# Vision-transformer layer on 8 cores: early hops on ScalarE's queue, two more banks for the last image's transposed scores, one step of K on ScalarE, and new orders

## The edit

- The early hops (pairs 0 and 1) are issued by ScalarE, in its own order, and no longer by SyncE. SyncE's order of loads, hops and stores is rearranged: the constants `token` and `embedding` come behind the first pixels, and loads stand ahead of hops more often.
- `low_part_of_k` (20 instructions) goes from GpSimd's `tensor_scalar` to a ScalarE activation with scale and bias.
- For the last image (n = 7, m = 1) the units u = 1 and 3 of the transposed scores go to the `SA` banks with a semaphore of their own, and wait for the last maximum or an exponential two units back instead of the exponential just before.
- The orders of all five engines are new; the first `fill` has 38 matmuls instead of 45, and other fills change in number.

```diff
-        score_t_done = sem("score_t_done")
+        score_t_done, beside_done = sem("score_t_done"), sem("beside_done")
...
+        def last_image(n, m):
+
+            return n == PAIRS - 1 and m == 1
+
+        def banks_of(n, m, u):
+
+            return SA if last_image(n, m) and u % 2 else ST
+
...
-            def hop_early(n, m):
-
-                if n == 0 and m == 0:
-                    sp.wait_ge(half_set, 1)
-                for s in range(1, SHIFTS):
-                    sp.wait_ge(early_packed[n][m][s], 1)
-                    sp.dma_start(x_pack[n % 2][ROWS * s:ROWS * (s + 1), m, 0:steps(s), :],
-                                 stage_of(m, s)[:, 0:steps(s), :]).then_inc(early_hop[n][m], 16)
-
...
-            load_tokens(); load(0, 0); load(0, 1); load_embedding(); hop_early(0, 0); load_place(); hop_early(0, 1)
-            load(1, 0); load_qkv(); load(1, 1); hop_early(1, 0); load(2, 0); load(2, 1); hop_early(1, 1); load(3, 0)
-            hop(2, 0); hop(2, 1); hop(2, 2); load(3, 1); load(4, 0); hop(3, 0); hop(3, 1); hop(3, 2); load(4, 1)
-            load_ffn(); load(5, 0); hop(4, 0); hop(4, 1); load(5, 1); hop(4, 2); hop(5, 0); load(6, 0); hop(5, 1)
-            hop(5, 2); load(6, 1); load(7, 0); hop(6, 0); load(7, 1); hop(6, 1); store(0); hop(6, 2); hop(7, 0)
-            hop(7, 1); hop(7, 2); store(2); store(1); store(3); store(5); store(4); store(6); store(7, 0); store(7, 1)
+            load(0, 0); load(0, 1); load_place(); load_embedding(); load_tokens(); load(1, 0); load_qkv(); load(1, 1)
+            load(2, 0); load(2, 1); load(3, 0); load(3, 1); hop(2, 0); hop(2, 1); hop(2, 2); load(4, 0); hop(3, 0)
+            load(4, 1); hop(3, 1); hop(3, 2); load_ffn(); load(5, 0); load(5, 1); hop(4, 0); hop(4, 1); hop(4, 2)
+            hop(5, 0); load(6, 0); load(6, 1); hop(5, 1); hop(5, 2); load(7, 0); hop(6, 0); hop(6, 1); store(0)
+            load(7, 1); hop(6, 2); hop(7, 0); store(2); hop(7, 1); hop(7, 2); store(1); store(4); store(3); store(6)
+            store(5); store(7, 0); store(7, 1)
...
-            def low_part_of_k(n, g, m=None):
-
-                at = columns(m, 1)
-                pool.wait_ge(k_raw_ready, qk_nth(n, g, m))
-                nc.gpsimd.tensor_scalar(k_lo[n % NQ][:, at, g, :], k_raw[:, g, at, :], mask_lo, max_row[g],
-                                        ALU.mult, ALU.add).then_inc(k_lo_ready, 1)
-
...
             inverse_deviation(0, 0, 0); pack_early(1, 0, 1); inverse_deviation(0, 0, 1); q_split(0, 0, 0)
-            k_split(0, 0, 0); q_split(0, 1, 0); pack_early(1, 1, 1); q_split(0, 0, 1); low_part_of_k(0, 0, 0)
-            k_split(0, 1, 0); low_part_of_k(0, 1, 0); inverse_deviation(0, 1, 0); normalise(0, 1, 0); q_split(0, 1, 1)
-            k_split(0, 0, 1); pack(2, 0); pack(2, 1); pack(2, 2); inverse_deviation(0, 1, 1); normalise(0, 1, 1)
-            q_split(1, 0, 0); q_split(1, 1, 0); low_part_of_k(0, 0, 1); k_split(0, 1, 1); k_split(1, 0, 0)
...
+            q_split(0, 1, 0); k_split(0, 0, 0); pack_early(1, 1, 1); k_split(0, 1, 0); k_split(0, 0, 1)
+            q_split(0, 0, 1); pack(2, 0); q_split(0, 1, 1); inverse_deviation(0, 1, 0); normalise(0, 1, 0); pack(2, 1)
+            pack(2, 2); inverse_deviation(0, 1, 1); normalise(0, 1, 1); k_split(0, 1, 1); q_split(1, 0, 0)
+            q_split(1, 1, 0); pack(3, 0); q_split(1, 0, 1); q_split(1, 1, 1); k_split(1, 0, 0); pack(3, 1); pack(3, 2)
...
+            def low_part_of_k(n, g, m=None):
+
+                at = columns(m, 1)
+                act.wait_ge(k_raw_ready, qk_nth(n, g, m))
+                nc.scalar.activation(k_lo[n % NQ][:, at, g, :], k_raw[:, g, at, :], ACT.Identity,
+                                     bias=max_row[g], scale=mask_lo).then_inc(k_lo_ready, 1)
 
...
-                act.wait_ge(score_t_done, 16 * n + 8 * m + 2 * u + 2)
+                if not last_image(n, m):
+                    act.wait_ge(score_t_done, 16 * n + 8 * m + 2 * u + 2)
+                elif u % 2:
+                    act.wait_ge(beside_done, u + 1)
+                else:
+                    act.wait_ge(score_t_done, 16 * n + 8 * m + u + 2)
...
-                nc.scalar.activation(probs[m][0:KEYS[kt], kt, 2 * jp:2 * jp + 2, :], both_banks(ST, KEYS[kt]), ACT.Exp,
+                nc.scalar.activation(probs[m][0:KEYS[kt], kt, 2 * jp:2 * jp + 2, :], both_banks(banks_of(n, m, u), KEYS[kt]), ACT.Exp,
...
+            def hop_early(n, m):
+
+                if n == 0 and m == 0:
+                    act.wait_ge(half_set, 1)
+                for s in range(1, SHIFTS):
+                    act.wait_ge(early_packed[n][m][s], 1)
+                    nc.scalar.dma_start(x_pack[n % 2][ROWS * s:ROWS * (s + 1), m, 0:steps(s), :],
+                                 stage_of(m, s)[:, 0:steps(s), :]).then_inc(early_hop[n][m], 16)
+
...
-            pack_early(0, 0, 2); pack_early(0, 1, 2); pack_early(1, 0, 2); keep_xhat(0, 0); keep_q(0, 0); keep_k(0, 0)
-            q_high(0, 0, 0); q_high(0, 1, 0); k_high(0, 0, 0); k_high(0, 1, 0); keep_xhat(0, 1); keep_q(0, 1)
-            pack_early(1, 1, 2); q_high(0, 0, 1); keep_k(0, 1); v_out(0); k_high(0, 0, 1); q_high(0, 1, 1)
...
-            exp(7, 0, 0); exp(7, 0, 1); keep_attn(6, 1); exp(7, 0, 2); exp(7, 0, 3); exp(7, 1, 0); copy_o(7, 0)
-            exp(7, 1, 1); exp(7, 1, 2); keep_xhat2(6); keep_attn(7, 0); exp(7, 1, 3); ffn_gelu(6); copy_o(7, 1)
-            keep_attn(7, 1); keep_xhat2(7, 0); ffn_gelu(7, 0); keep_xhat2(7, 1); ffn_gelu(7, 1)
+            pack_early(0, 0, 2); hop_early(0, 0); pack_early(0, 1, 2); hop_early(0, 1); pack_early(1, 0, 2)
+            keep_xhat(0, 0); keep_k(0, 0); keep_q(0, 0); hop_early(1, 0); q_high(0, 0, 0); q_high(0, 1, 0)
+            k_high(0, 0, 0); keep_xhat(0, 1); k_high(0, 1, 0); low_part_of_k(0, 0, 0); keep_q(0, 1); keep_k(0, 1)
+            pack_early(1, 1, 2); hop_early(1, 1); k_high(0, 0, 1); q_high(0, 0, 1); low_part_of_k(0, 1, 0)
...
+            copy_o(6, 0); exp(6, 1, 1); low_part_of_k(7, 1); exp(6, 1, 2); keep_attn(6, 0); keep_xhat2(5)
+            exp(6, 1, 3); ffn_gelu(5); copy_o(6, 1); exp(7, 0, 0); exp(7, 0, 1); keep_attn(6, 1); exp(7, 0, 2)
+            exp(7, 0, 3); exp(7, 1, 0); exp(7, 1, 1); copy_o(7, 0); exp(7, 1, 2); exp(7, 1, 3); keep_xhat2(6)
+            keep_attn(7, 0); ffn_gelu(6); copy_o(7, 1); keep_attn(7, 1); keep_xhat2(7, 0); ffn_gelu(7, 0)
+            keep_xhat2(7, 1); ffn_gelu(7, 1)
...
-            pack_early(0, 0, 0); pack_early(0, 0, 1); pack_early(0, 1, 0); pack_early(0, 1, 1); prepare(); place(0, 0)
-            statistics(0, 0, 0); place(0, 1); normalise(0, 0, 0); pack_early(1, 0, 0); statistics(0, 0, 1)
-            spread_k(0, 0, 0); spread_q(0, 0, 0); spread_k(0, 1, 0); spread_q(0, 1, 0); normalise(0, 0, 1)
...
+            pack_early(0, 0, 1); pack_early(0, 0, 0); pack_early(0, 1, 1); pack_early(0, 1, 0); prepare(); place(0, 0)
+            statistics(0, 0, 0); normalise(0, 0, 0); place(0, 1); statistics(0, 0, 1); spread_q(0, 0, 0)
+            spread_k(0, 0, 0); spread_q(0, 1, 0); normalise(0, 0, 1); spread_k(0, 1, 0); pack_early(1, 0, 0)
+            pack_early(1, 1, 0); spread_k(0, 0, 1); spread_k(0, 1, 1); spread_q(0, 0, 1); maximum(0, 0, 0)
...
-                upto(pe, exp_ready, unit)
+                if not last_image(n, m) or u == 0:
+                    upto(pe, exp_ready, unit)
+                elif u == 1:
+                    pe.wait_ge(max_ready, 4 * B)
+                else:
+                    pe.wait_ge(exp_ready, unit - 1)
+                pair = banks_of(n, m, u)
+                done = beside_done if last_image(n, m) and u % 2 else score_t_done
                 for g in range(G):
                     for b in range(2):
                         r = slice(32 * (2 * jp + b), 32 * (2 * jp + b) + 32)
                         c = slice(BANK * b + g * W, BANK * b + (g + 1) * W)
-                        mm(ST[0:rows, c], k_hi[n % NQ][r, m, g, t0:t0 + rows], q_hl[n % NQ][r, m, g, :],
+                        mm(pair[0:rows, c], k_hi[n % NQ][r, m, g, t0:t0 + rows], q_hl[n % NQ][r, m, g, :],
                            start=True, stop=False)
                     for b in range(2):
                         r = slice(32 * (2 * jp + b), 32 * (2 * jp + b) + 32)
                         c = slice(BANK * b + g * W, BANK * b + (g + 1) * W)
-                        last = mm(ST[0:rows, c], k_lo[n % NQ][r, m, g, t0:t0 + rows], q_max[m][r, g * W:(g + 1) * W],
+                        last = mm(pair[0:rows, c], k_lo[n % NQ][r, m, g, t0:t0 + rows], q_max[m][r, g * W:(g + 1) * W],
                                   start=False, stop=True)
                         if g == G - 1:
-                            last.then_inc(score_t_done, 1)
+                            last.then_inc(done, 1)
...
-            fill(45); embed(0, 0); embed(0, 1); fill(2); embed(0, 2); embed(0, 3); fill(4); turn_xhat(0, 0, 0)
-            fill(3); project_k(0, 0); project_q(0, 0); fill(9); turn_xhat(0, 0, 1); fill(3); scores(0, 0, 0)
```

(90 more changed lines are left out.)

142 lines of the change are left out of this document (46 added, 96 removed).

## The program it belongs to

```python
# x: (128, 3, 196, 196); 14x14 patches of 14x14 pixels, 3 channels: 196 patches + 1 class token; width 128
tokens = einsum('bsd,hd->bsh', patches, W) + b
h = concatenate([cls, tokens], axis=1) + pos                  # (128, 197, 128)
def attn(z):                                                  # 8 heads of 16
    Q, K, V = z @ q_proj + q_bias, z @ k_proj + k_bias, z @ v_proj + v_bias
    P = softmax(Q @ K.T / 4, axis=-1)
    return concat_heads(P @ V) @ out_w.T
h = h + attn(layernorm(h))
h = h + (gelu(layernorm(h) @ tril(W1).T + b1) @ tril(W2).T + b2)
```

## The kernel as it stood

| | before |
|---|---|
| time, 3 runs | median 228.03 us (225.44 to 237.72) |
| profiled execution | 227.49 us; its slowest core's span 225.7 us |
| spans of the 8 cores | 221.5, 219.7, 225.7, 220.8, 223.3, 221.1, 221.3, 220.5 us |
| mean granted TensorE clock, per core | 0.992, 0.998, 0.977, 0.985, 0.974, 0.991, 0.983, 0.992 |
| busy, slowest core | PE 207.5 us (92%), DVE 154.6 (69%), ACT 134.0 (59%), POOL 137.6 (61%) |
| PE busy in 140 to 165 us | 24.77 of 25 us |
| ACT busy in 140 to 165 us | 20.24 of 25 us |
| DMA engines' busy share, 0 to 60 us | 0.75, 0.88, 0.80 in three stretches of 20 us |

### Profiler output for the unedited kernel

How to read it: one execution, slowest core, us unless ns; L and a number is a source line. 1 busy time by engine, 2 the same in 40 slices (tenths; PEclk the granted TensorE clock), 3 DMA queues, 4 the chain that set the end, 5 groups by cost and what they waited for, 6 DMA issues and landing times.

```text
span 225.7 us, 5636 instructions; the slowest of 8 cores (219.7 to 225.7 us)
## 1 busy us (share of the span) xinstructions
PE 207.5 (92%) x2165; PEld 159.2 (71%) x2165; DVE 154.6 (69%) x400; ACT 134.0 (59%) x211; POOL 137.6 (61%) x145
## 2 busy tenths in 40 slices
PE   7977789967999999999979999999999999999993
PEld 5866566746977867976867686878786676776562
DVE  4453767650487987968967899696898887573181
ACT  2220654271078455796568768967967886955711
POOL 0001679961969689986899995809946359007050
PEclk9999999995699999999999999999999999999999
DMA  5968789999289661699493311110010000020011
GB/s 93 108 161 150 110 119 132 117 161 105 75 168 137 119 100 50 101 153 128 85 138 98 86 34 51 37 39 0 3 36 3 3 1 4 0 74 0 4 36 36
DMA packets 16765, 17.25 MB, mean 76 GB/s; under 512 B 1620, under 2 KB 14536, under 8 KB 16738
## 3 DMA queue, kind: packets, MB, share of 16 engines
q1 hardware_dynamic: 16738, 16.89, 44.8%
HBM read 8.48 MB, written 1.61 MB: 45 GB/s over the span
## 4 chain that ended last, share of the span: by engine, by line
PE 39%; POOL 20%; DMA 16%; SPq 9%; issue 7%; ACT 4%; DVE 4%; POOLq 0%; DVEq 0%; ACTq 0%
DMA pixels<-in_x 12%; POOL x_stage L322 9%; PE pv L870 7%; PE st L848 5%; PE ln L753 4%; SPq L247 4%; DMA pixels_beside<-in_x 4%; SPq L277 3%; PE ffn L923 3%; PE ffn L905 2%; PE sa L818 2%; PE st L853 2%; PE qkv L934 2%; PE pv L883 2%; POOL x_tok L347 2%
## 5 line engine op out<-in xcount | busy, mean ns | idle before, releaser
L612 DVE TENSOR_REDUCE row_max<-sa 100x4 fp32r<-100x788 f32 (+1 forms) x64 | 62.4, 975 | 23.3 <-PE sa L818 22.8
L484 ACT ACTIVATE probs<-st 100x792 f32<-100x792 f32 (+1 forms) x64 | 53.2, 831 | 35.7 <-PE st L853 34.6
L753 PE MATMUL ln<-wtok_sb,x_pack 126*100 126x128 f32 x280 | 38.1, 291 | 4.6 <-DMA x_pack<-x_stage 4.6
L336 POOL TENSOR_TENSOR rstd<-var,neg_half 100x4 f32<-100x4 f32 (+1 forms) x19 | 17.5, 920 | 38.5 <-DVE var L574 38.2
L753 PEld LDWEIGHTS ln<-wtok_sb,x_pack 126*100 126x100 f32 x280 | 34.6, 179 | 6.8 <-DMA x_pack<-x_stage 4.0
L322 POOL COPY x_stage<-pixels 84x980 f32<-84x980 f32 (+1 forms) x18 | 31.5, 1770 | 7.5 <-DMA pixels<-in_x 4.8
L848 PE MATMUL st<-q_hl,k_hi 32*100 32x198 f32 (+1 forms) x256 | 33.7, 293 | 0.7 <-ACT probs L484 0.4
L848 PEld LDWEIGHTS st<-q_hl,k_hi 32*100 32x100 f32 (+1 forms) x256 | 21.1, 160 | 14.2 <-issue 7.7
L818 PE MATMUL sa<-k_hi,q_hl 32*100 32x198 f32 (+1 forms) x256 | 27.4, 291 | 1.3 <-POOL q_hl L372 0.6
L853 PE MATMUL st<-q_max,k_lo 32*100 32x198 f32 (+1 forms) x256 | 28.6, 252 | 0.0
L870 PE MATMUL pv<-probs,v 97*32 97x198 f32 (+1 forms) x512 | 25.3, 334 | 0.3 <-DVE q_max L622 0.2
(11 more groups left out here) (99 smaller groups left out, 367.3 us busy)
## 6 DMA issues: line engine op xcount, KB each, us to landing
pixels<-in_x SPq DMA_DIRECT2D x42, 150.1 KB
x_pack<-x_stage SPq DMA_DIRECT2D x26, 162.4 KB
x_pack<-x_stage SPq DMA_DIRECT2D x14, 129.9 KB
pixels_beside<-in_x SPq DMA_DIRECT2D x6, 150.1 KB
out<-out_sb SPq DMA_DIRECT2D x7, 100.0 KB
out<-out_sb SPq DMA_DIRECT2D x7, 96.0 KB
x_pack<-probs SPq DMA_DIRECT2D x2, 162.4 KB
wtok_sb<-in_wtok SPq DMA_DIRECT2D x1, 315.0 KB
```

Source lines behind the costliest of these rows:

```text
L336: nc.gpsimd.tensor_tensor(rstd[i][:, at], var[i][:, at], neg_half[:, at], ALU.pow)\
L484: nc.scalar.activation(probs[m][0:KEYS[kt], kt, 2 * jp:2 * jp + 2, :], both_banks(ST, KEYS[kt]), ACT.Exp, scale=DK ** -0.5).then_inc(exp_r ...
L612: nc.vector.reduce_max(row_max[m][0:rows, qt, 64 * jp:64 * jp + 64].rearrange("p (j c) -> p j c", j=2)[:, :, DK:DK + G], both_banks(SA, ro ...
L753: last = mm(psum[0:rows, c:c + D], x_pack[n % 2][0:k, m, t, t0:t0 + rows], wtok_sb[0:k, t, :], start=t == 0, stop=t == STEPS - 1)
```

## A guess before measuring

Pixel arrival, packing and hops bound the kernel to about 60 us, then dense TensorE. From 228 us, 4 to 6 less in the first stage and 1 less at the end gave 222 us, range 217 to 228.

## On the chip

New time over old: 1.032, so slower.

| | before | after |
|---|---|---|
| time, median | 227.0 us | 235.07 us |
| ratio | | 1.032, 95% interval 1.020 to 1.044: slower |
| profiled execution | 227.49 us | 233.45 us |
| median span of the 8 cores | 221.2 us | 229.0 us |
| busy, slowest core: PE, DVE, ACT, POOL | 207.5, 154.6, 134.0, 137.6 us | 206.8, 154.5, 143.5, 125.5 us |

The account below looks back on a forecast made before the run.

Parts of the forecast that it names:

- The step that failed: First stage, to about 60 us: hops on ScalarE free SyncE's queue to load early, pair 2 some 3 to 5 us earlier.
- Clock: First stage, pair 2's embedding: after TensorE's wait its clock halves, 40 matmuls take 7.9 us, 3.1 us lost.
- The strongest way to the other side: On ScalarE: one fixed order delays exponentials freeing score banks, 1.2 us for each of 8 pairs: 232 us; slower 0.08.
- K's low part: Dense stage: moving it frees 8 us and more on GpSimd, costs ScalarE 1.2 us a pair, buys little.
- The last image: End of the kernel: its four exponentials need 3.3 us back to back; about 1 us of 2.8 comes through.

## Afterwards

### Why the prediction was wrong: a hop that was issued earlier landed six microseconds later

The forecast was 222 us, between 217 and 228; measured was 235.07 us against 227.0, a ratio of 1.032 (1.020 to 1.044), so the kernel got slower. The main cause: with the early hops (the small transfers that bring the packed copies of pairs 0 and 1 to TensorE's operand) issued by ScalarE, SyncE no longer waits for the packs ahead of them and queues the next images at the DMA engines first, and the small hops that TensorE needs land behind them. Hops of pair 0 issued by 11.4 us let TensorE start only at 20.8 us, where hops issued by 12.6 us had let it start at 15.0 us, and the first exponential ended at 55.6 us instead of 45.0 (median of the cores). This part alone, put into the kernel before, made it slower by a ratio of 1.027 (1.016 to 1.038); the whole change gave 1.032.

- **The step that failed.** The prediction said that hops on ScalarE leave SyncE's queue free to load early, and that pair 2 would therefore come 3 to 5 us earlier. Pair 1's pixels were indeed issued at 4.9 us instead of 16 and pair 2's at 16.3 instead of 26.6, but pair 2's embedding started 11 us later (median 61.3 us against 49.9), because those of pairs 0 and 1 had been held up. The prediction counted SyncE's blocking only as a loss. The blocking also kept the engines clear: SyncE issued pair 1's pixels only behind pair 0's hops. In bytes (1 KB is 1024 bytes): ahead of pair 0's first hops stood the constants, two images and the embedding weights, 68 + 900 + 315 = 1283 KB; after the change it was three images and all early constants, 1350 + 200 + 315 + 68 + 192 = 2125 KB. At the rates of the changed kernel's trace (88 GB/s to 8 us, 146 to 16 us, 161 to 20 us) 2.5 MB had been moved by 20 us, about those bytes and the two hops of together 292 KB. The hop was served nearly last: its first packet ran at 15.5 to 17.8 us, when SyncE's queue had begun or finished 1901 to 1947 KB. The prediction had the number that warned of it, DMA engines 75 to 88% busy in the first 60 us, and used it only to cut the gain.
- **It was not the issuing queue.** With the hops issued by SyncE again, but behind the same bytes, the first embedding started at 21.2 to 21.8 us; from ScalarE it was 19.7 to 21.8 us. From ScalarE with pair 1's pixels held back until the hops had landed it was 15.2 to 15.8 us. The Trainium skill's page "DMA: Bandwidth & Descriptors", section "Issuing engines are not separate DMA queues", says that transfers from any engine run on the same 16 DMA engines, and that a second issuer only saves issue time. These runs agree: the second queue gave about 1 us. The Trainium skill's page "DMA: Bandwidth & Descriptors", section "Queues, rings and completion order", says that each DMA engine goes round-robin between its queues by packets; by that rule the hop would share the engines with the pixels and land well before all of them. The trace shows no such lead: issued from 9.3 us on, ScalarE's queue moved its first packet only at 17.0 us (core 0), and the measurement decides here. Why it stood so long is not shown.
- **Holding loads back helps only if the hold ends after the hop is issued or landed.** Letting SyncE wait for pair 0's hops to land before it issued pair 1's pixels cured the first wait (8 us to 2 us) but pair 1's hops then stood behind the pixels of pair 2 and TensorE waited 8.2 us; the kernel took 1.016 times as long as the one before. A hold that ended with the pack let pair 2's pixels go 1.1 us before the hop, and cost a wait of 6.0 us; the ratio was 1.022. With hops and loads in the old order on one queue the first wait was 2.5 us and the one for pair 1's first image gone, and the median span fell from 229.0 to 224.5 us, against 221.2 us before the change.
- **Clock.** The prediction priced the half clock at pair 2's embedding at 3.1 us. After the change the clock fell much earlier, in the wait for the first hop, and 20 matmuls took 4.56 instead of 2.40 us. With 40 more matmuls on zeros in that wait the clock stayed full and the time did not move (1.033 against 1.032, each within about 0.01). While the data is that late, the clock at this place is not what sets the end.
- **The strongest way to the other side.** The prediction named a slower outcome of 232 us, near the measured 235, but by another road: ScalarE, with K's low part, delaying the exponentials by 1.2 us a pair. This did not happen. From the first exponential to the first of pair 7 took 148.0 us before and 147.5 after, although ScalarE was busy 9.5 us longer in all. That 232 lies near the measured time is chance.
- **K's low part.** The prediction said that moving it from GpSimd to ScalarE buys little. GpSimd was relieved of 12.1 us, ScalarE took 9.5 us more, and the stage between the first exponential and pair 7 got 0.5 us shorter (1.8 us by the median of the cores), under new orders too; the part of this step alone was not separated. One such step costs 0.71 us on ScalarE and not 0.62.
- **The last image.** The prediction gave 1 us for its transposed scores in two more banks, and that was nearly right. Its four exponentials took 4.2 us instead of 6.1; two copies that now stand behind the last of them take 1.2 us back, and about 0.7 us is left.
- **Still open.** With the old order of hops and loads put back into the changed kernel some 2 us of span over the kernel before stay, 3.3 between the two profiles: the first exponential is 1.4 us late, the first one of pair 1 4.1 us. The trace has a wait of 2.5 us for pair 1's second image and the half clock from 40 to 50 us there, under other fills and a new order; what each of them costs was not separated, and the timed ratio (1.015, 0.983 to 1.047) does not show that anything is left.

### What to carry to other kernels

Before a blocking wait is taken out of a queue, list what it keeps back, and ask what small transfer will then stand behind it. Where the DMA engines are nearly full, price a transfer by the bytes queued ahead of it over the measured rate, and not by when it is issued or by whom. If a critical small transfer must come from another engine, hold the bulk loads until it has been issued or has landed, at every place where it occurs and not at the first alone.
